# Two graph-attention layers on one core: the second layer's operand in quarters, part of its making on GpSimd, one more unit by DMA, one more comparison on VectorE

## The chip, the core and the metric

The kernel runs on one core of a Trainium2 chip: TensorE (matmuls, into PSUM), VectorE, ScalarE, GpSimd, the SyncE queue and 16 DMA engines. The metric is device microseconds of one execution; three runs of the kernel before gave 715.59, 717.24 and 720.25, median 717.24.

## What is computed

```python
def reference(x, adj, ...):                    # x 4096 x 128, adj 4096 x 4096 (0/1, one in 2048 set)
    h = maximum(layernorm(x), 0)
    x = x + L0(h, adj)                         # one head: softmax over neighbours of s_src + s_dst, times H
    h = maximum(layernorm(x), 0)
    return x + L1(h, adj)

def L1(x, adj, W, a, gamma, beta):             # 4 heads of 32
    h = (x @ W).reshape(N, 4, 32)
    e = si[:, :, None] + sj.T[None]            # si, sj: h times the two halves of a
    e = where(e > 0, e, 0.2 * e)
    attn = softmax(where(adj > 0, e, -9e15), axis=-1)
    out = einsum('nhm,mhd->nhd', attn, h).reshape(N, 128)
    return gamma * (out - mean) * rsqrt(var + 1e-5) + beta
```

## The kernel before

The first layer (to about 265 us) reads the adjacency, keeps it transposed in SBUF as `adjT` (one byte an entry) and writes the projected rows of the second layer to `hx`. The change is in the second layer.

exp(leakyrelu(si + sj)) is a product of a factor of the row and one of the column, with one pair of factors where si + sj > 0 ("near") and another elsewhere ("far"). So the second layer needs no exponentials of edges: it compares, masks with the adjacency, and multiplies 0/1 matrices with scaled rows. There are 4 heads `h` and 2 halves `g` of the nodes, eight **windows** (h, g) of 16 **units** (`NU`); a unit is 256 source nodes against 2048 targets, and takes 32 near and 32 far matmuls (`multiply`, L1417; the far ones count as an own step).

- *Comparison.* ScalarE compares the score row `srow[g]` with `nsj` (`compare_unit`, L684); of the units in `DVE_UNITS` it does one half and VectorE the other (`compare_second`, L1023). A unit lies in one of 8 slots (slots 0 to 5 in `arena_a`, 6 and 7 in `arena_b`), free again when the far step of the unit eight before is done (`rest_used`).
- *Mask.* VectorE ands the unit with the adjacency (`keep_near`, L1032): `q_made`.
- *Near step*, then the unit becomes its complement within the adjacency: by VectorE for the units in `FLIPPED` (`flip_far`, L1041), for the others by a DMA that adds the adjacency (GpSimd's queue, L536: it waits for `q_used`, signals `rest_in`). *Far step* after that.
- *Order on TensorE* (`PE_ORDER`): near 0 and 1 together (`near_first`), near 2 to 5, far 0, far 1, near 6, far 2, far 3, then near n and far n - 3 for n = 7 to 15, far 13, and far 14 and 15 together (`far_last`), bank by bank.
- *Operand.* `v1` holds the scaled rows of a head as three bf16 parts (high, middle, low). It is made in 8 chunks of 4 blocks by a chain: product on VectorE (`v1_product`, L371 and L373), high part on ScalarE (L392), remainder on VectorE (L380), middle on ScalarE (L397), low on VectorE (L385). The dictionary `V1_STARTS` spreads the chunks of head h over the pairs of units from the middle of window (h - 1, 1) into window (h, 0). Four buffers `prods` take the products.
- *End of a window.* In the next window, at its second pair (`jj` = 1), VectorE sums the eight PSUM banks into `res` (`sums`, L1053), where `near_first` waits for each bank (`bank_read`). At jj = 2 to 4 it scales and adds near and far, and divides (`fin_...`, L1067 to L1101); `fin_lone` makes rows for nodes without neighbours (`lone`).
- *Order by hand.* `pair(h, g, jj)` writes out VectorE's order of two units and what goes between; the loop behind L710 writes out ScalarE's. `at` counts pairs, 8 to a window.
- *SyncE* loads the score row for a window when the comparisons of the window two before are done, later `gam`, `bet` and the rows `o_x1_half` for the residual.
- *Tail.* GpSimd adds beta to those rows (L543, eight operations), then multiplies five of eight groups of normalised rows with gamma and adds (L549, L552). VectorE takes the last sums, `fin_...`, statistics (L1200, L327 to L335) and the other groups; SyncE stores.

Of the kernel before, what the change touches and what calls it, by code (L numbers as in the profile page):

```python
# [22 lines left out]
def gnn_two_layers(nc, x, adj, w_fc, b_fc, w_att, b_att, w1, a1, gamma, beta, out):  # L23
# [13 lines left out]
    N, D = x.shape  # L37
# [26 lines left out]
    with ctx:  # L64
# [6 lines left out]
        def part(arena, at, shape, dt):  # L71
# [10 lines left out]
            if len(shape) == 4:  # L82
# [17 lines left out]
        PRODS = 4  # L100
# [13 lines left out]
        NCH = NB // CH  # L114
        GROUPS = 2 * NB
# [19 lines left out]
        ident = sb("ident", [P, P], f32)  # L135
        ident_h = sb("ident_h", [P, P], f16)
        ones = sb("ones", [P, P], f32)
        wx1_hsum0 = sb("wx1_hsum0", [P, E1 + D], f32)
        wx1, hsum0 = wx1_hsum0[:, 0:E1], wx1_hsum0[:, E1:E1 + D]
        hsum1 = sb("hsum1", [P, HEADS, C1], f32)  # L140
        gam_bet = sb("gam_bet", [P, 2 * CH * C1], f32)
        gam, bet = gam_bet[:, 0:D], gam_bet[:, D:2 * D]
        agg_prod = sb("agg_prod", [P, 2 * CH * C1], f32)
        agg = agg_prod[:, 0:2 * C0].rearrange("p (k c) -> p k c", k=2)
        cent_hT = sb("cent_hT", [P, 4, D], f32)
        cent, hT = cent_hT[:, 0:2, :], cent_hT[:, 2:4, :]
        prods = [v.rearrange("p (j b c) -> p j b c", b=2, c=C1)
                 for v in (gam_bet[:, :], agg_prod[:, :], wx1_hsum0[:, 0:2 * CH * C1],
                           cent_hT[:, :, :].rearrange("p k d -> p (k d)")[:, 0:2 * CH * C1])]
# [23 lines left out]
        siT = [part(arena_d, 0, [P], f32)[0:HEADS * GB, :], hT[0:HEADS * GB, 1, :]]  # L173
# [94 lines left out]
        v1_made = sem("v1_made")  # L268
        v1_prod = sem("v1_prod")
# [67 lines left out]

        V1_STARTS = {c - 4: (0, c) for c in range(5, NCH)}
# [17 lines left out]
        def v1_chunk(h, c):  # L356

            js = slice(c * CH, (c + 1) * CH)
            prod4 = prods[(h * NCH + c) % PRODS]
            dst = v1[:, c * 2 * CH:(c + 1) * 2 * CH]  # L360
            return prod4, prod4.rearrange("p j b c -> p (j b) c"), dst, js

        def v1_product(dve, h, c):
            prod4, _, _, js = v1_chunk(h, c)
            m = h * NCH + c
            if m >= PRODS:
                dve.wait_ge(v1_made, m - PRODS + 1)
            elif m == PRODS - 1:
# [1146 lines left out]
```

## Time and profile before

| | us |
|---|---|
| median of three runs | 717.24 |
| the profiled execution: time | 717.72 |
| its span, first to last instruction | 715.8 |
| busy in the span: PE / VectorE / ScalarE / GpSimd | 618.3 / 574.6 / 517.0 / 122.7 |
| matmuls of the heads (L1417), first to last | 278.7 to 689.6 |

A row of the order of time tells when a run of instructions began (us from the start of the span), how long it took, the engine, the line, the operation, what it writes and reads, how many; in brackets how long the engine had been idle and what ended that. Matmul ends are modelled. A group of instructions tells shapes, count, busy us and mean ns of one.

### The profile page before, as it was taken

To read this page: it belongs to the slowest core of one execution; us is meant where nothing else is said; L and a number is where in the kernel's file an instruction comes from. 1 tells how busy PE (TensorE), PEld (TensorE's weight loads), DVE (VectorE), ACT (ScalarE), POOL (GpSimd) and SP (SyncE) were. 2 spreads that over 40 slices of the span, in tenths; PEclk is the share of its full clock that TensorE was granted. 3 is DMA by queue.
4 is the path that set the end of the run, shared out by engine and by line. 5 is a ranking of instruction groups with operands and counts; after the bars stand their busy time and mean duration, and the time that the engine had idled before them with its cause. 6 is when DMAs were issued, how large, how long until landed. Compare 5 with 4: busy or idle time off the path is not lost.

```text
span 715.8 us, 22925 instructions
## 1 busy us (share of the span) xinstructions
PE 618.3 (86%) x9998; PEld 535.4 (75%) x9998; DVE 574.6 (80%) x1043; ACT 517.0 (72%) x479; POOL 122.7 (17%) x150
## 2 busy tenths in 40 slices
PE   0899999999999962999898898997998998999750
PEld 0776666666666642999898898996998987999750
DVE  5884676564664546888999989999989999989988
ACT  1783655555465337999799897998997998997431
POOL 0000010100100110130221212212202302202474
PEclk9999999999999975899999999999999999999985
DMA  7883799998988022673892793866757927938622
GB/s 232 319 298 128 285 383 359 380 349 339 362 308 360 22 76 78 125 151 96 157 205 66 139 208 67 170 154 115 139 136 136 170 83 150 188 89 168 128 87 91
DMA packets 33632, 134.13 MB, mean 187 GB/s; under 512 B 3712, under 2 KB 12800, under 8 KB 24064
## 3 DMA queue, kind: packets, MB, share of 16 engines
q0 software_dynamic: 12672, 46.14, 34.3%
q1 hardware_dynamic: 20000, 86.19, 31.9%
q8 instruction: 79, 1.29, 0.7%
q10 hardware_dynamic: 864, 0.36, 0.2%
q14 instruction: 17, 0.14, 0.1%
HBM read 82.28 MB, written 4.26 MB: 121 GB/s over the span
## 4 chain that ended last, share of the span: by engine, by line
PE 46%; DVE 42%; ACT 5%; issue 4%; DMA 1%; SPq 0%; DVEq 0%; ACTq 0%
PE ps L1340 23%; PE ps L1417 16%; DVE arena_a L1032 9%; DVE arena_a L1023 6%; DVE arena_b L1053 4%; DVE arena_b L1032 4%; PE ps L1298 4%; DVE arena_a L1041 3%; ACT arena_a L684 3%; PE ps L1282 2%; DMA arena_b<-in_x_dram 1%; DVE arena_b L1041 1%; DVE arena_b L1023 1%; DVE arena_b L385 1%; DVE cent_hT L1200 1%
## 5 line engine op out<-in xcount | busy, mean ns | idle before, releaser
L1417 PE MATMUL ps<-arena_b,arena_a 128*128 128x99 bf16 x6144 | 293.7, 209 | 31.1 <-DVE arena_a L1032 25.7
L1417 PEld LDWEIGHTS ps<-arena_b,arena_a 128*128 128x128 fp8e4 x6144 | 282.0, 98 | 37.7 <-issue 17.0
L684 ACT ACTIVATE arena_a<-arena_a,nsj 128x2048 int8<-128x2048 f32 x136 | 263.1, 1994 | 20.3 <-PE ps L1417 19.1
L1340 PE MATMUL ps<-arena_b,adjT 128*128 128x388 bf16 x1024 | 174.4, 327 | 1.5 <-DVE arena_b L834 1.5
L1340 PEld LDWEIGHTS ps<-arena_b,adjT 128*128 128x128 fp8e4 x1024 | 99.0, 97 | 67.8 <-issue 1.8
L1032 DVE TENSOR_TENSOR arena_a<-arena_a,adjT 128x1024 uint32<-128x1024 uint32 x96 | 116.1, 1219 | 15.6 <-ACT arena_a L684 9.8
L570 ACT ACTIVATE adjT<-ps 128x1024 uint16<-128x1024 uint16 x64 | 62.4, 1020 | 84.4 <-PE ps L1298 84.3
L1417 PE MATMUL ps<-arena_b 128*128 128x99 bf16 x2048 | 101.7, 209 | 10.5 <-DVE arena_b L1032 10.2
L536 POOL DMA_DIRECT2D arena_a<-adjT x72 | 64.9, 901 | 261.1 <-PE ps L1417 261.1
L1417 PEld LDWEIGHTS ps<-arena_b 128*128 128x128 fp8e4 x2048 | 95.1, 98 | 11.7 <-issue 5.9
L684 ACT ACTIVATE arena_b<-arena_a,nsj 128x2048 int8<-128x2048 f32 x48 | 93.3, 1995 | 0.2
L780 DVE TENSOR_SCALAR arena_a<-arena_a 128x2048 fp8e4<-128x2048 int32 x48 | 58.5, 1220 | 21.9 <-DMA arena_a<-in_adj_dram 18.7
L1023 DVE TENSOR_SCALAR arena_a<-arena_a,nsj 128x2048 int8<-128x2048 f32 x56 | 71.9, 1284 | 0.0
L517 POOL TENSOR_TENSOR bd<-bd,hx 128x128 f32<-128x128 f32 x32 | 14.8, 464 | 249.4 <-ACT hx L655 245.1
L1032 DVE TENSOR_TENSOR arena_b<-arena_b,adjT 128x1024 uint32<-128x1024 uint32 x32 | 44.4, 1387 | 2.2 <-ACT arena_b L684 0.6
L926 DVE RECIPROCAL rstd<-std 128x2 f32<-128x2 f32 x16 | 2.6, 165 | 47.6 <-ACT std L638 47.6
L578 ACT ACTIVATE arena_a<-arena_a,columns 128x2048 fp8e4<-128x2048 int32 x16 | 32.1, 2005 | 9.5 <-DMA arena_a<-in_adj_dram 9.5
L1298 PEld LDWEIGHTS ps<-ident_h,arena_a 128*128 128x128 f16 x512 | 31.4, 98 | 5.5 <-DVE arena_a L780 1.4
L1298 PE MATMUL ps<-ident_h,arena_a 128*128 128x128 f16 x512 | 34.2, 219 | 1.1 <-ACT adjT L570 1.1
L1053 DVE TENSOR_REDUCE arena_b<-ps 128x132 f32<-128x396 f32 x64 | 31.2, 560 | 2.0 <-PE ps L1417 2.0
L1041 DVE TENSOR_TENSOR arena_a<-arena_a,adjT 128x1024 uint32<-128x1024 uint32 x24 | 28.6, 1219 | 2.3 <-PE ps L1417 2.3
L536 POOL DMA_DIRECT2D arena_b<-adjT x16 | 16.4, 1027 | 63.3 <-PE ps L1417 63.3
(161 smaller groups left out, 464.5 us busy)
## 6 DMA issues: line engine op xcount, KB each, us to landing
arena_a<-in_adj_dram SPq DMA_DIRECT2D x64, 1024.0 KB, 6.9
arena_a<-adjT POOLq DMA_DIRECT2D x72, 512.0 KB, 6.0
arena_a<-si_rows SPq DMA_DIRECT2D x8, 1024.0 KB, 6.9
arena_b<-adjT POOLq DMA_DIRECT2D x16, 512.0 KB, 5.0
arena_b<-in_x_dram SPq DMA_DIRECT2D x4, 512.0 KB, 7.2
arena_b<-in_x_dram SPq DMA_DIRECT2D x16, 128.0 KB, 5.2
x_rows<-arena_b SPq DMA_DIRECT2D x16, 128.0 KB, 2.3
arena_a<-x_rows SPq DMA_DIRECT2D x2, 1024.0 KB, 6.9
```

The lines of the kernel that those rows point to most:

```text
L536: pool.dma_start(unit_u16[slot(u)], adj_word[:, n, g * HALF:(g + 1) * HALF], accum_op=ALU.add).then_inc(rest_in[slot(u)], 16)
L570: nc.scalar.activation(to, of, ACT.Copy, scale=KEEP, bias=KEEP_HALVES if q else KEEP_SIGNS).then_inc(adj_kept, 1)
L578: nc.scalar.activation(mask[0], stage[0], ACT.Sign, bias=neg_half[:, :], saturate=False).then_inc(masked_act, 1)
L684: last = nc.scalar.activation(unit_i8[slot(u)][:, :, p], srow[g], ACT.Sign, scale=-1.0, bias=nsj[:, h, jj * 4 + 2 * k + p:jj * 4 + 2 * k + ...
L780: nc.vector.tensor_scalar(mask[q], stage[q], 0.0, -0.5, ALU.is_gt, ALU.add, saturate=False).then_inc(masked, 1)
L1023: nc.vector.tensor_scalar(unit_i8[slot(u)][:, :, 1], srow[g], nsj[:, h, j:j + 1], float(ONE), ALU.is_gt, ALU.mult).then_inc(cmp_dve, 1)
L1032: nc.vector.tensor_tensor(unit_u32[slot(u)], unit_u32[slot(u)], adjacency(g, jj, k), ALU.bitwise_and).then_inc(q_made, 1)
L1041: nc.vector.tensor_tensor(unit_u32[slot(u)], unit_u32[slot(u)], adjacency(g, n // 2, n % 2), ALU.bitwise_xor).then_inc(rest_made, 1)
L1053: nc.vector.tensor_reduce(res[:, 2 * n:2 * n + 2].rearrange("p a b c -> p (a b) c"), ps_acc[:, n, 0:4 * W1].rearrange("p (a s c) -> p a c ...
L1298: last = nc.tensor.transpose(ps_words[hf][:, a * P:(a + 1) * P], mask_words[q][:, a * P:(a + 1) * P], ident_h[:, :])
L1340: last = nc.tensor.matmul(ps_l0[s % 2][B % 2], adj_f8[:, J // 2, B * P:(B + 1) * P, J % 2], v0[:, J, :], start=(J == 0), stop=(J == NB - 1))
L1417: return nc.tensor.matmul(ps_acc[:, n // 2, at:at + W1], unit_f8[slot(u)][:, n * P:(n + 1) * P, p], v1[:, group].rearrange("q s c -> q (s ...
```

## The change

- `v1` is made in four quarters of 8 blocks (`v1_quarter`); the products use two buffers. Tables of their own place each step. Products 0 and 1 of heads 1 to 3 run on GpSimd beside the sums of window (h - 1, 0), product 2 beside those of (h - 1, 1), product 3 on VectorE. Quarter 0 of head 0 is made on VectorE alone, in halves.
- Rows for lone nodes are made on GpSimd, behind these products. All of it stands in GpSimd's program order behind the window's last adjacency addition, and waits for the first sum.
- Unit 13 leaves `FLIPPED`: its far form is made by a DMA addition. Unit 10 joins `DVE_UNITS`.
- Near and far are scaled in one operation (`fin_factors`).
- The score-row load, and the loads of the residual rows, wait for far 13 too (`rest_used`).
- On ScalarE, the second compare of head 0 goes ahead of the copies.

```diff
-        DVE_UNITS = (1, 3, 5, 7, 9, 11, 12, 13, 15)
+        DVE_UNITS = (1, 3, 5, 7, 9, 10, 11, 12, 13, 15)
-        FLIPPED = (1, 3, 13, 14, 15)
-        FIN_STEPS = 7
+        FLIPPED = (1, 3, 14, 15)
+        FIN_STEPS = 5
...
+        V1_PRODUCTS = {0: (0, 2), 2: (0, 3)}
+        V1_HIGHS = {1: (0, 1), 2: (0, 2), 4: (0, 3)}
+        V1_RESTS = {1: (0, 1), 2: (0, 2), 4: (0, 3)}
+        V1_MIDDLES = {2: (0, 1), 3: (0, 2), 5: (0, 3)}
+        V1_LOWS = {2: (0, 1), 3: (0, 2), 5: (0, 3)}
+        EARLY_MIDDLES = [2]
         for h in range(1, HEADS):
-            for c in range(NCH):
-                V1_STARTS[(2 * h - 1) * PAIRS + 2 + c] = (h, c)
+            at = (2 * h - 1) * PAIRS
+            V1_HIGHS.update({at + 5: (h, 0), at + 7: (h, 1), at + 10: (h, 2), at + 11: (h, 3)})
+            V1_RESTS.update({at + 5: (h, 0), at + 7: (h, 1), at + 10: (h, 2), at + 11: (h, 3)})
+            V1_MIDDLES.update({at + 6: (h, 0), at + 9: (h, 1), at + 11: (h, 2), at + 12: (h, 3)})
+            V1_LOWS.update({at + 6: (h, 0), at + 9: (h, 1), at + 11: (h, 2), at + 12: (h, 3)})
+            V1_PRODUCTS[at + 10] = (h, 3)
...
+        def v1_product(eng, waiter, h, q):
+            prod4, _, _ = v1_quarter(q)
+            js = slice(q * QB, (q + 1) * QB)
+            if h * NQ + q >= 2:
+                waiter.wait_ge(v1_made, h * NQ + q - 1)
+            waiter.wait_ge(exps_made, 4 if q else 2)
             bd_h = bd[:, h, js, :]
+            eng.tensor_copy(prod4[:, :, :, DH], bd_h)
             rows = hx[:, js, h * DH:(h + 1) * DH]
+            eng.tensor_tensor(prod4[:, :, :, 0:DH], rows.unsqueeze(2).to_broadcast([P, QB, 2, DH]),
+                              bd_h.unsqueeze(3).to_broadcast([P, QB, 2, DH]), ALU.mult)\
                 .then_inc(v1_prod, 1)
...
+            def row_free(w):
+                sp.wait_ge(cmp_act, (w + 1) * NU)
+                sp.wait_ge(cmp_dve, (w + 1) * DVE_CMPS)
+                sp.wait_ge(rest_used, w * NU + NU - 2 + 2)
+            for w in range(2, 2 * HEADS):
+                row_free(w - 2)
+                rows(w // 2, w % 2)
...
             for g in range(2):
-                sp.wait_ge(cmp_act, (2 * HEADS - 1 + g) * NU)
-                sp.wait_ge(cmp_dve, (2 * HEADS - 1 + g) * DVE_CMPS)
+                row_free(2 * HEADS - 2 + g)
...
+            def summing(h, g):
+                pool.wait_ge(bank_read, (2 * h + g + 1) * BANKS + 1)
+            def rows_for_lone(h, g):
+                if h + g > 0:
+                    pool.wait_ge(head_out, 2 * h + g)
+                nc.gpsimd.tensor_tensor(lone_rows, lone[:, g * GB:(g + 1) * GB].unsqueeze(2).to_broadcast([P, GB, DH]),
+                                        hsum1[:, h:h + 1, 0:DH].to_broadcast([P, GB, DH]), ALU.mult)\
+                    .then_inc(lone_made, 1)
+            for h in range(HEADS):
+                for g in range(2):
+                    for n in range(NU):
+                        if n not in FLIPPED:
+                            add_adjacency(h, g, n)
+                    summing(h, g)
+                    if g == 0 and h < HEADS - 1:
+                        v1_product(nc.gpsimd, pool, h + 1, 0)
+                        v1_product(nc.gpsimd, pool, h + 1, 1)
+                    if g == 1 and h < HEADS - 1:
+                        v1_product(nc.gpsimd, pool, h + 1, 2)
+                    rows_for_lone(h, g)
             pool.wait_ge(gb_in, 32)
...
-            for c in range(1, 4):
-                v1_high(act, 0, c)
             compare_unit(0, 0, 0, 1)
-            for c in range(1, 4):
-                v1_middle(act, 0, c)
-            v1_high(act, 0, 4)
-            v1_middle(act, 0, 4)
...
+            def fin_factors(h, g):
                 dve.wait_ge(bank_read, (2 * h + g + 2) * BANKS)
                 dve.wait_ge(exps_made, 4)
+                factors = ac[:, h, :, g * GB:(g + 1) * GB].rearrange("p k n -> p n k")
+                nc.vector.tensor_tensor(res, res, factors.unsqueeze(3).to_broadcast([P, GB, 2, C1]), ALU.mult)\
+                    .then_inc(fin_steps, 1)
...
                 if before and jj == 1:
                     sums(*before)
-                    first_rest(at - 2)
-                    product(at - 1)
+                    if g == 0:
+                        v1_low(dve, *V1_LOWS[at])
...
                 if at == 0:
-                    first_chunk()
+                    first_quarter()
+                if at == 2:
+                    v1_low(dve, *V1_LOWS[at])
                 take(1)
+                if at == 0:
+                    second_half()
+                    v1_product(nc.vector, dve, 0, 1)
...
+                if at in V1_LOWS and at > 2 and jj > 1:
+                    v1_low(dve, *V1_LOWS[at])
                 if before and jj == 2:
-                    low(at - 5)
-                    product(at - 1)
-                    fin_near(*before)
+                    fin_factors(*before)
+                if at in V1_RESTS:
+                    v1_first_rest(dve, *V1_RESTS[at])
```

## Rows read from the trace of the kernel before

**Rows 1.** Windows (1, 1) and (2, 0): bounds, length, busy us of each engine, clock, DMA
```profile
434.47:484.10 49.63, 48.55 (x1075) 47.86 (x1072) 48.61 (x68) 45.47 (x34) 10.92 (x11) 1.00 0.69 141
484.10:534.86 50.76, 46.34 (x1009) 45.23 (x1009) 47.07 (x60) 48.54 (x31) 10.21 (x11) 1.00 0.67 137
```
**Rows 2.** Order of time, TensorE: near 15 (476.83, 528.35, 577.13), near 6 (501.22, 549.98)
```profile
476.83 1.58 PE L1417 MATMUL ps<-arena_b 128*128 128x99 bf16 x32
...
501.22 1.60 PE L1417 MATMUL ps<-arena_b 128*128 128x99 bf16 x32 [1.86 <-DVE arena_b L1032]
...
528.35 1.58 PE L1417 MATMUL ps<-arena_b 128*128 128x99 bf16 x32
...
549.98 1.61 PE L1417 MATMUL ps<-arena_b 128*128 128x99 bf16 x32 [0.61 <-DVE arena_b L1032]
...
577.13 1.58 PE L1417 MATMUL ps<-arena_b 128*128 128x99 bf16 x32
```
**Rows 3.** Order of time, VectorE: first sums of window (2, 0), then into (2, 1)
```profile
484.02 3.90 DVE L1053 TENSOR_REDUCE arena_b<-ps 128x132 f32<-128x396 f32 x8
...
529.97 1.23 DVE L1041 TENSOR_TENSOR arena_b<-arena_b,adjT 128x1024 uint32<-128x1024 uint32 x1 [1.64 <-PE ps L1417]
...
534.78 3.90 DVE L1053 TENSOR_REDUCE arena_b<-ps 128x132 f32<-128x396 f32 x8
...
548.71 1.22 DVE L1032 TENSOR_TENSOR arena_b<-arena_b,adjT 128x1024 uint32<-128x1024 uint32 x1
```
**Rows 4.** Groups of instructions by form, VectorE, from 320 us on
```profile
L1023 DVE TENSOR_SCALAR arena_a<-arena_a,nsj 128x2048 int8<-128x2048 f32 x49 | 62.9, 1284 | 0.0
...
L1067 DVE TENSOR_TENSOR arena_b<-arena_b,arena_d 128x528 f32<-128x528 f32 x8 | 5.7, 707 | 0.0
...
L1085 DVE TENSOR_TENSOR arena_b<-lone,hsum 128x512 f32<-128x512 f32 x8 | 5.5, 685 | 0.0
...
L380 DVE TENSOR_TENSOR gam_bet<-gam_bet,arena_b 128x264 f32<-128x264 f32 x6 | 2.6, 426 | 0.0
...
L373 DVE TENSOR_TENSOR gam_bet<-hx,bd 128x256 f32<-128x256 f32 x6 | 2.5, 420 | 0.0
```
**Rows 5.** Order of time, start of head 0: ScalarE, then TensorE's near 6 and near 15
```profile
274.04 0.43 ACT L392 ACTIVATE arena_b<-agg_prod 128x264 bf16<-128x264 f32 x1 [2.02 <-DVE agg_prod L373]
...
275.19 2.00 ACT L684 ACTIVATE arena_a<-arena_a,nsj 128x2048 int8<-128x2048 f32 x1
...
281.22 11.45 ACT L684 ACTIVATE arena_a<-arena_a,nsj 128x2048 int8<-128x2048 f32 x6
...
298.90 1.60 PE L1417 MATMUL ps<-arena_b 128*128 128x99 bf16 x32
...
327.74 1.58 PE L1417 MATMUL ps<-arena_b 128*128 128x99 bf16 x32
```
**Rows 6.** Order of time, window (3, 1): VectorE, GpSimd, TensorE
```profile
671.50 6.49 DVE L1032 TENSOR_TENSOR arena_b<-arena_b,adjT 128x1024 uint32<-128x1024 uint32 x1
671.65 5.24 POOL L543 TENSOR_TENSOR arena_a<-arena_a,gam_bet 128x512 f32<-128x512 f32 x4
...
678.05 2.85 PE L1417 MATMUL ps<-arena_b 128*128 128x99 bf16 x32 [3.05 <-DVE arena_b L1032]
```
**Rows 7.** Stretch by window: near unit 14 of window (3, 1), columns as in rows 1
```profile
677.80:680.70 2.90, 2.65 (x33) 2.65 (x34) 2.79 (x4) 0.00 (x0) 0.00 (x0) 0.50 0.19 34
```
**Rows 8.** Order of time, last sums and tail: GpSimd and VectorE
```profile
684.89 5.08 POOL L543 TENSOR_TENSOR arena_a<-arena_a,gam_bet 128x512 f32<-128x512 f32 x4 [7.99 <-DMA arena_a<-x_rows]
...
687.18 3.91 DVE L1053 TENSOR_REDUCE arena_b<-ps 128x132 f32<-128x396 f32 x8 [2.05 <-PE ps L1417]
...
691.79 1.76 DVE L1071 TENSOR_TENSOR arena_b<-arena_b,arena_d 128x528 f32<-128x528 f32 x1
...
700.38 3.19 DVE L1200 BATCH_NORM_STATS2 cent_hT<-hx 128x6 f32<-128x128 f32 x16
```
**Rows 9.** The adjacency additions of L536, from issue to landing
```profile
DMA to landing us min/median/max: 4.5/5.8/9.4
```

More of the change, by code:

```diff
@@ L114, in gnn_two_layers @@
         NCH = NB // CH
+        QB = 8
+        NQ = NB // QB
         GROUPS = 2 * NB
@@ L354, in times_added, with v1_quarter @@
             return len([v for v in added if v <= u and slot(v) == slot(u)])
[L356 to L368, printed above, removed]
-                dve.wait_ge(exps_made, 4)
+        def v1_quarter(q, js=slice(0, QB)):
+            prod4 = prods[q % 2][:, js]
+            dst = v1[:, 2 * (q * QB + js.start):2 * (q * QB + js.stop)]
+            return prod4, prod4.rearrange("p j b c -> p (j b) c"), dst
@@ L466, in _ @@
             first_rows(1)
-            with sp.Fori(1, HEADS) as h:
-                for g in range(2):
-                    wait_value(sp, cmp_act, h * (2 * NU) + (g + 1 - 2) * NU)
-                    wait_value(sp, cmp_dve, h * (2 * DVE_CMPS) + (g + 1 - 2) * DVE_CMPS)
-                    rows(h, g)
-            sp.wait_ge(v1_made, HEADS * NCH)
+            def row_free(w):
[5 more added lines that the diff above has]
+                rows(w // 2, w % 2)
+            sp.wait_ge(v1_made, HEADS * NQ)
             for to, vector in ((gam, gamma), (bet, beta)):
@@ L531, in _, with add_adjacency @@
                 sums(s)
-            for u in added:
-                h, g, n = u // (2 * NU), u // NU % 2, u % NU
+            def add_adjacency(h, g, n):
+                u = (2 * h + g) * NU + n
                 pool.wait_ge(q_used, u + 3)
@@ L1168, in pair @@
                     flip_far(h, g, 2 * jj - 3)
+                if at in V1_LOWS and at > 2 and jj > 1:
+                    v1_low(dve, *V1_LOWS[at])
                 if before and jj == 2:
-                    low(at - 5)
-                    product(at - 1)
-                    fin_near(*before)
-                if at == 0:
-                    for c in range(1, 4):
-                        v1_first_rest(dve, 0, c)
-                if not before or jj != 1:
-                    first_rest(at - 2)
-                if before and jj == 2:
-                    fin_far(*before)
+                    fin_factors(*before)
+                if at in V1_RESTS:
+                    v1_first_rest(dve, *V1_RESTS[at])
                 if before and jj == 3:
                     fin_den(*before)
-                    fin_lone(*before)
-                if at == 0:
-                    for c in range(1, 4):
-                        v1_low(dve, 0, c)
-                    v1_first_rest(dve, 0, 4)
-                if at == 1:
-                    v1_low(dve, 0, 4)
-                if not before or jj != 1:
-                    low(at - 4)
-                if not before or jj > 1:
-                    product(at)
+                if at in V1_PRODUCTS:
+                    v1_product(nc.vector, dve, *V1_PRODUCTS[at])
                 if before and jj == 3:
```

138 lines of the change are left out of this document (60 added, 78 removed).

## The prediction

> **What bounds the kernel now.** I read the page's engine table, then the table by window of the attention heads, TensorE's order of time, and VectorE's order of time at one window boundary; last the start of the heads and the tail. A window (h, g) is one head and one half of the nodes; eight of them fill about 289 to 687 us.
>
> One step (near or far of one unit, 32 matmuls) takes 1.43 us: from near 6 to near 15 TensorE does 19 steps in 528.35 - 501.22 = 27.13 us, and again in 577.13 - 549.98 = 27.15 us [rows 2]. So a window of 32 steps costs 45.7 us gapless, and in both windows the whole loss lies between the end of near 15 and the start of near 6 of the next window, where 12 steps (17.14 us) stand. At the boundary into (2, 0) that stretch takes 501.22 - 478.26 = 22.96 us (5.8 lost), into (2, 1) 549.98 - 529.78 = 20.20 us (3.06 lost) [rows 2]. VectorE is 47.1 to 48.6 us busy in windows of 49.6 to 50.8 us, ScalarE 45.5 to 48.5 [rows 1]: no engine has room, but the bound is the boundary.
>
> There a chain on VectorE sets the time: the flip of unit 15 waits 1.64 us for TensorE to be done with it, then come unit 1, unit 2, the eight sums (534.78 to 538.7), units 3, 4, 5, two flips, the closing arithmetic, and unit 6, which starts at 548.71 and lets TensorE go on at 549.98 [rows 2, 3]. Only what is put into or taken out of this chain counts in a window.
>
> **The change, term by term.** (Sums against the profiled run: span 715.8, time 717.7; that is 0.5 above the median.)
>
> *Start of head 0.* ScalarE today waits 2.02 us for the four-block products before compare unit 1, which starts at 275.19 although ScalarE was free at 272.02, and its unit 2 starts only at 281.22, because copies that wait for VectorE stand in between [rows 5]. After the change unit 1 goes straight on at about 272.1 and unit 2 follows at 274.1: 7.1 us earlier. Units 2 to 5 took 11.45 us; with one quarter copy and one early middle (0.7 each, scaled from 264 elements at 0.43) unit 5 is ready at about 287, where it was 292.7. Unit 6 takes 3.8 more behind another copy (291.5); VectorE needs two flips, one remainder, one product and the mask behind unit 5, and reaches unit 6 at 292.5, so near 6 goes at 293.8 where it went at 298.90: 5.1 us. From there to near 15 today loses 28.84 - 27.14 = 1.7 us [rows 5], mostly to four-block operands; I take 1.2 back. **-6.3**; bounds 0 (VectorE's four serial steps on half quarters cost what they free) and -8.8 (7.1 + 1.7).
>
> *Windows (h, 0), three of them.* Ahead of the sums two operations of 264 go: the sums start 484.02 - 478.26 = 5.76 us after near 15 there, 534.78 - 529.78 = 5.0 in (2, 1), where none stand [rows 2, 3]: -0.75. Between sums and unit 6 stood six operations of 264 or 256 elements (0.43) and two of 528 (0.71), 4.0 us; now there are two of 528, one of 512 (0.69) and one multiply of 1056, at most 1.3 by starts (twice 528 less one start): 3.4 [rows 4]. So -0.6. The lone rows, 0.69 on VectorE today, stood behind unit 6: 0. Later in the window the added compare (1.28) and three quarter operations lie in VectorE's remaining room (50.8 - 47.1 = 3.7 us [rows 1]); their cover is thin, and if it is gone they cost up to 1.3 a window. **3 x -1.35 = -4.0**; bounds -2 and +1.3 each.
>
> *Windows (h, 1) of heads 0 to 2.* On VectorE one product (0.42 [rows 4]) and the second factor multiply's start go: -0.5. Against it, GpSimd now does, from the first sum on, two products of 512, two small copies and the lone rows. Its nearest row is four operations of 512 in 5.24 us, 1.31 each [rows 6]; with copies of about 0.25 (an estimate: a fifth of such an operation), 3 x 1.31 + 0.5 = 4.4 us. It starts some 0.7 us into the sums, which take 3.9 [rows 3], so 1.2 us hang over. What that costs is shown at 671.50: a two-input VectorE operation that takes 1.22 takes 6.49 while GpSimd's four operations run, and ends when they end [rows 6]. Sums are not touched: eight in 3.91 us beside GpSimd's additions of 684.89 [rows 8]. So the compare of unit 3, next on VectorE, starts 1.2 late, and unit 6 with it. The compare has one input; no row here has one beside GpSimd, so its block is between 0 and 1.2, and the mask behind it has two inputs. I take 1.2. **3 x (+1.2 - 0.5) = +2.1**; bounds -0.5 and, with GpSimd at twice the price, +5.1 each. In (h, 0) one product and the lone rows are 3.0 us and stay beside the sums.
>
> The Trainium skill (SBUF — State Buffer, "Who interferes with whom") states that a VectorE operation with two SBUF inputs or in a two-port mode is shut out by a GpSimd operation for its whole length, while a reduction never is. By that rule the compare is shut out too if it runs in the two-port mode, and the sum stays; if it were free, each (h, 1) would lose less. The trace agrees for the mask and the sums (6.49 against 1.22; 3.91 for eight), shows nothing for the compare, and differs in one point: the mask was held over four GpSimd operations, not one.
>
> *Unit 13 by DMA.* A flip (1.22) leaves the end of the window, where VectorE has room: 0. The transfer must land before far 13: five steps, 7.15 us, after near 13, less 0.5 to issue. Landings are 4.5 / 5.8 / 9.4 us [rows 9]; the median fits with 0.9 to spare, a late one costs up to 2.7. The score-row load of 1 MB, which would delay it, moves past far 13; it then runs 7 us beside far_last and near_first, its end touching the next window's first addition, which is needed a little after VectorE is. 0; bound +0.5 a window. The tenth comparison takes 2 us a window off ScalarE, which was not last: 0.
>
> *Window (3, 1).* GpSimd's first four additions of beta stood at 671.65 and held the mask of unit 14 for 5.27 us; TensorE waited 3.05 us, and then ran 32 matmuls in 2.85 us against 1.6 at a granted clock of 0.50, its 1.2 GHz level [rows 6, 7]. GpSimd now reaches those additions only behind the first sum of the last window, so both go, and one product: **-4.8**; bounds -3 and -5.5.
>
> *Tail.* The same move brings a debt. Let S be the first sum of the last window (687.18 before). From S + 0.7 GpSimd does the lone rows, all eight additions (today over at S + 2.8 [rows 8]), then eight operations of gamma for the first half: 17 x 1.31 = 22.3 us, so it is busy to about S + 25 with VectorE's turns between. VectorE's closing operations have two inputs and wait: already today one of 0.7 takes 1.76, and the statistics behind them start at 700.38 = S + 13.2 [rows 4, 8]. Now the first factor multiply gets in only where GpSimd pauses, between its fourth and fifth addition (S + 7) or behind the eighth (S + 12); five such operations in turn with GpSimd's end at S + 19 to S + 20.6. The statistics (3.2) pass beside GpSimd as they did, but the seven small steps behind them (about 1 us alone) wait again until GpSimd is done, about S + 26 where they ended near 13.2 + 3.2 + 1 = S + 17.4. S + 26.2 less S + 17.4: **+8.8**. If every GpSimd operation lets one VectorE operation in, the closing operations end near S + 12, and the same small steps wait until S + 24.4: still +7. Bounds +2 (they are let through) and +10.
>
> Sum: -6.3 - 4.0 + 2.1 - 4.8 + 8.8 = **-4.2**, span 711.6, time 713.5, and 713.0 beside the median.
>
> **Rivals.**
>
> *The tail costs little.* If the small steps and closing operations are not held (the 17 GpSimd operations then only end late), the tail costs +2 and the change is worth 11.0: 706. For it: small operations may slip in between. Against it: operations of 0.7 were held for 1.1 us today. 0.18.
>
> *GpSimd's products cost more (slower than before).* Rows of 32 with two repeated operands have no row; at 2.6 us a product, (h, 1) hangs over 2.6 more and (h, 0) 1.1, and the next window's first addition is issued later too: 3 x 3.7 = +11, that is 724. It decides from 1.4 us more a head on (4.2 / 3). Against it: gamma's repeated rows cost the same 1.3. 0.14.
>
> *The start gains nothing*, because VectorE, with eight blocks in one piece, is what is late there instead of ScalarE: the quarter then frees what it costs, and the sum is +2.1: 719. 0.15.
>
> **How the numbers follow.** The forecast holds 0.53, its own range 709.5 to 717. Two runs of this kernel can be told apart at about 1%, 7.2 us. Faster by more than that takes the first rival and the lower edge of the forecast: 0.26. Slower by more (above 724.4): half of the GpSimd rival and some of late transfers and thin cover together: 0.12. The rest 0.62. For 8 in 10 the range leaves out the outer half of each of the two far rivals: 705 to 721.
>
> **What would show it.** Start: near 6 of head 0 near 294, ScalarE's unit 2 near 274. Windows: near 15 to near 15 about 50.2 and 49.5 us (51.5 and 48.8 before); a compare of unit 3 of 2.5 us beside GpSimd in (h, 1) would bear out the block, one of 1.28 would refute it. No mask of 6 us in (3, 1). Tail: first sum to end of span 37 us (28.6 before), closing operations spread over 15 us. A far 13 that waits for its DMA, or VectorE without a pause in (h, 0), would make it wrong upwards; a tail near 30 us, downwards.

## The result, and the profile after

The changed kernel takes 705.88 us (median of 4 runs, 705.43 to 706.61), the kernel before 718.29 (four runs, the three above and one more): ratio 0.9836, 95% interval 0.9816 to 0.9856. It is faster by 1.6%; forecast were 713.0 us and most likely a difference under 1%. It lies just inside the range given, at its lower edge. The profiled execution's span is 703.6 us against 715.8, that is -12.2 us where the sum said -4.2. The page of the changed kernel begins so; the third line is the chain that ended last, shares by engine:

```profile
span 703.6 us, 22794 instructions
...
PE 615.2 (87%) x9998; PEld 531.7 (76%) x9998; DVE 562.0 (80%) x949; ACT 498.0 (71%) x439; POOL 151.5 (22%) x184
...
PE 61%; DVE 30%; ACT 3%; issue 3%; DMA 1%; SPq 0%; DVEq 0%; ACTq 0%
```

In the kernel before, that last line reads:

```profile
PE 46%; DVE 42%; ACT 5%; issue 4%; DMA 1%; SPq 0%; DVEq 0%; ACTq 0%
```

VectorE's share of the chain has fallen, TensorE's risen. Where the 12.2 us are is read from TensorE's order of time, by the marks of the prediction: near 6 of head 0 (292.52), near 15 of every window (319.67, 516.69, 564.99, 615.20, 665.00). These rows answer to [rows 2, 5, 6]:

```profile
285.28 1.62 PE L1421 MATMUL ps<-arena_b,arena_a 128*128 128x99 bf16 x32 [1.32 <-DVE arena_b L393]
...
292.52 1.61 PE L1421 MATMUL ps<-arena_b 128*128 128x99 bf16 x32 [0.26 <-DVE arena_b L1061]
...
319.67 1.58 PE L1421 MATMUL ps<-arena_b 128*128 128x99 bf16 x32
...
516.69 1.58 PE L1421 MATMUL ps<-arena_b 128*128 128x99 bf16 x32
...
564.99 1.58 PE L1421 MATMUL ps<-arena_b 128*128 128x99 bf16 x32
...
615.20 1.58 PE L1421 MATMUL ps<-arena_b 128*128 128x99 bf16 x32
...
656.38 5.89 PE L1421 MATMUL ps<-arena_b,arena_a 128*128 128x99 bf16 x128 [1.32 <-DVE arena_a L1061]
...
665.00 1.58 PE L1421 MATMUL ps<-arena_b 128*128 128x99 bf16 x32
```

In the kernel before, near 15 of (3, 0) stood at 628.64 and that of (3, 1) at 682.29, and VectorE's first reduction for the heads, which the change does not touch, at 264.69; it is at 264.12 after, so 0.57 us lie ahead of the heads. The whole account, in us (forecast beside it):

| stretch | before | after | difference | forecast |
|---|---|---|---|---|
| up to the first reduction for the heads | 264.69 | 264.12 | -0.57 | 0 |
| from there to near 15 of (0, 0) | 63.05 | 55.55 | -7.50 | -6.3 |
| three windows (h, 1), near 15 to near 15 | 48.78 each | 48.30 each | -1.4 | +2.1 |
| three windows (h, 0) | 51.52 each | 50.21 each | -3.9 | -4.0 |
| window (3, 1) | 53.65 | 49.80 | -3.9 | -4.8 |
| near 15 of (3, 1) to the first sum | 4.89 | 4.89 | 0 | 0 |
| first sum to the end (tail) | 28.62 | 33.71 | +5.1 | +8.8 |

The windows (h, 1) were to lose by GpSimd's new work. VectorE's and GpSimd's order of time at the boundary into (2, 1), which answers to [rows 3, 4]:

```profile
523.12 3.90 DVE L1082 TENSOR_REDUCE arena_b<-ps 128x132 f32<-128x396 f32 x8
526.93 1.28 DVE L1052 TENSOR_SCALAR arena_a<-arena_a,nsj 128x2048 int8<-128x2048 f32 x1
...
523.74 0.21 POOL L379 COPY late<-bd 128x16 f32<-128x16 f32 x1 [9.97 <-DVE arena_b L1082]
523.89 1.04 POOL L381 TENSOR_TENSOR late<-hx,bd 128x512 f32<-128x512 f32 x1
524.89 0.20 POOL L379 COPY cent_hT<-bd 128x16 f32<-128x16 f32 x1
525.04 1.04 POOL L381 TENSOR_TENSOR cent_hT<-hx,bd 128x512 f32<-128x512 f32 x1
526.05 1.04 POOL L555 TENSOR_TENSOR spare<-lone,hsum 128x512 f32<-128x512 f32 x1
```

Two products, two copies and the lone rows take 523.74 to 527.09, 3.35 us: they end with the sums (527.02), and the compare of unit 3 starts on time and takes its 1.28 us. A product of 512 with both inputs repeated costs 1.04 us, cheaper than the nearest row's 1.31.

The tail after, VectorE first, then GpSimd (answers to [rows 8]):

```profile
669.89 3.91 DVE L1082 TENSOR_REDUCE arena_b<-ps 128x132 f32<-128x396 f32 x8 [2.05 <-PE ps L1421]
673.83 1.34 DVE L1097 TENSOR_TENSOR arena_b<-arena_b,arena_d 128x1056 f32<-128x1056 f32 x1
675.20 1.65 DVE L1102 TENSOR_TENSOR arena_b<-arena_b 128x528 f32<-128x528 f32 x1
...
681.44 3.19 DVE L1206 BATCH_NORM_STATS2 cent_hT<-hx 128x6 f32<-128x128 f32 x16
...
685.36 1.13 DVE L332 TENSOR_SCALAR mv<-cent_hT 128x16 f32<-128x16 f32 x1
...
689.01 5.37 DVE L1247 SCALAR_TENSOR_TENSOR hx<-hx,mv,late 128x128 f32<-128x128 f32 x4
694.42 3.10 DVE L1254 SCALAR_TENSOR_TENSOR arena_a<-hx,rstd,arena_a 128x128 f32<-128x128 f32 x4
...
671.57 12.18 POOL L576 TENSOR_TENSOR arena_a<-arena_a,late 128x512 f32<-128x512 f32 x8
...
695.59 1.26 POOL L585 TENSOR_TENSOR arena_a<-hx,arena_a 128x512 f32<-128x512 f32 x1
```

and the same row scalings in the kernel before:

```profile
705.32 1.14 DVE L1243 SCALAR_TENSOR_TENSOR hx<-hx,mv,gam_bet 128x128 f32<-128x128 f32 x4
706.49 2.15 DVE L1250 SCALAR_TENSOR_TENSOR arena_a<-hx,rstd,arena_a 128x128 f32<-128x128 f32 x4
```

From the first sum S to the statistics it is 11.55 us after, 13.20 before: the closing operations do meet the eight additions, but they are let in between them (one of 0.70 takes 1.65), and there are two fewer. The small steps end at S + 18.05 (17.39 before). The loss stands behind them: the row scalings and the last two operations take 12.1 us (689.01 to 701.07) where they took 7.95 (705.32 to 713.27), since GpSimd, held up by the additions, is at gamma without a pause until 696.85. Before it had the first half's gamma done at 702.82 and stood idle until 707.17.

### The profile page after: what moved, and what is told of

Its sections match the earlier page's. It is cut to its first block, busy times and chain, and to the rows that moved or that the text cites. A ratio compares the mean times of both kernels' runs of the same rounds, so it can differ in the third digit from the quotient of the medians.

```text
span 703.6 us, 22794 instructions
## 1 busy us (share of the span) xinstructions
PE 615.2 (87%) x9998; PEld 531.7 (76%) x9998; DVE 562.0 (80%) x949; ACT 498.0 (71%) x439; POOL 151.5 (22%) x184
## 4 chain that ended last, share of the span: by engine, by line
PE 61%; DVE 30%; ACT 3%; issue 3%; DMA 1%; SPq 0%; DVEq 0%; ACTq 0%
PE ps L1421 31%; PE ps L1344 24%; DVE arena_a L1061 5%; DVE arena_a L1052 4%; DVE arena_b L1082 4%; PE ps L1302 4%; DVE arena_a L1070 3%; PE ps L1286 2%; ACT arena_a L717 2%; DMA arena_b<-in_x_dram 1%; DVE arena_b L1061 1%; DVE arena_b L1097 1%; DVE arena_b L1070 1%; DVE hx L1247 1%; DVE cent_hT L1206 1%
## 5 line engine op out<-in xcount | busy, mean ns | idle before, releaser
L717 ACT ACTIVATE arena_a<-arena_a,nsj 128x2048 int8<-128x2048 f32 x128 | 245.6, 1992 | 20.7 <-PE ps L1421 19.4
L1061 DVE TENSOR_TENSOR arena_a<-arena_a,adjT 128x1024 uint32<-128x1024 uint32 x96 | 115.9, 1219 | 12.4 <-ACT arena_a L717 5.6
L546 POOL DMA_DIRECT2D arena_a<-adjT x80 | 76.6, 957 | 155.5 <-PE ps L1421 155.5
L1052 DVE TENSOR_SCALAR arena_a<-arena_a,nsj 128x2048 int8<-128x2048 f32 x64 | 82.5, 1289 | 0.0
L1061 DVE TENSOR_TENSOR arena_b<-arena_b,adjT 128x1024 uint32<-128x1024 uint32 x32 | 39.1, 1221 | 2.0 <-DVE arena_b L1052 0.5
L1070 DVE TENSOR_TENSOR arena_b<-arena_b,adjT 128x1024 uint32<-128x1024 uint32 x16 | 19.6, 1225 | 16.5 <-PE ps L1421 16.5
```

Source lines behind the costliest of these rows:

```text
L546: pool.dma_start(unit_u16[slot(u)], adj_word[:, n, g * HALF:(g + 1) * HALF], accum_op=ALU.add).then_inc(rest_in[slot(u)], 16)
L717: last = nc.scalar.activation(unit_i8[slot(u)][:, :, p], srow[g], ACT.Sign, scale=-1.0, bias=nsj[:, h, jj * 4 + 2 * k + p:jj * 4 + 2 * k + ...
L1052: nc.vector.tensor_scalar(unit_i8[slot(u)][:, :, 1], srow[g], nsj[:, h, j:j + 1], float(ONE), ALU.is_gt, ALU.mult).then_inc(cmp_dve, 1)
L1061: nc.vector.tensor_tensor(unit_u32[slot(u)], unit_u32[slot(u)], adjacency(g, jj, k), ALU.bitwise_and).then_inc(q_made, 1)
L1070: nc.vector.tensor_tensor(unit_u32[slot(u)], unit_u32[slot(u)], adjacency(g, n // 2, n % 2), ALU.bitwise_xor).then_inc(rest_made, 1)
```

## Experiments

**ScalarE's order at the start, alone.** The kernel before, with ScalarE's half of unit 1 ahead of the high copies and the whole of unit 2 ahead of the middle ones:

```diff
+            compare_unit(0, 0, 0, 1)
             for c in range(1, 4):
                 v1_high(act, 0, c)
-            compare_unit(0, 0, 0, 1)
+            compare_unit(0, 0, 1, 0)
...
-                        if at > 0:
+                        if at > 1:
```

> The kernel before with one change: at the start of head 0 ScalarE does compare unit 1 ahead of the three high parts, and unit 2 ahead of the three middle parts. Theory (ScalarE's order at the start is what made head 0 late): ScalarE's compare of unit 2 starts near 275.5 us instead of 281.2, near 15 of head 0 comes 4 to 6 us earlier, and so does the end: about 713 where the kernel before has 718. Rival (the quarters, a shorter chain on VectorE, brought it): under 1 us.

Measured: 714.38 us, ratio 0.9945 (0.9924 to 0.9967). ScalarE, then TensorE's near 15 of head 0:

```profile
271.64 1.99 ACT L684 ACTIVATE arena_a<-arena_a,nsj 128x2048 int8<-128x2048 f32 x1
...
274.91 3.88 ACT L684 ACTIVATE arena_a<-arena_a,nsj 128x2048 int8<-128x2048 f32 x2
...
323.71 1.58 PE L1418 MATMUL ps<-arena_b 128*128 128x99 bf16 x32
```

Near 15 comes 4.0 us earlier than in [rows 5], 3.7 of them behind the first reduction (264.41 here). So the order alone is about half of the 7.5 us; the other half comes with the rest of the change there, the quarters. How it divides among fewer copies, earlier middles and VectorE's half quarters was not tried.

**The beta additions late, alone.** The kernel before, with one wait ahead of them:

```diff
             pool.wait_ge(gb_in, 32)
+            pool.wait_ge(bank_read, 2 * HEADS * BANKS + 1)
```

> The kernel before with one change: GpSimd's eight additions of beta wait for the first of the last sums. Theory (the additions held the mask in the last window, and behind the sums they lengthen the tail): no mask over 2 us in the last window, its near 15 comes about 4 us earlier, the stretch from first sum to the end of the span grows from 28.6 by about 5 us; the time within 1.5 us of before. Rival A (the long mask had another cause): a mask of 6 us remains. Rival B (the tail is free): 4 us faster.

Measured: 718.52 us, ratio 1.0009 (0.9993 to 1.0025). VectorE's mask of unit 14 and its first sum:

```profile
671.18 1.22 DVE L1033 TENSOR_TENSOR arena_b<-arena_b,adjT 128x1024 uint32<-128x1024 uint32 x1
...
682.29 3.91 DVE L1054 TENSOR_REDUCE arena_b<-ps 128x132 f32<-128x396 f32 x8 [2.05 <-PE ps L1418]
```

The mask of 6.49 us [rows 6] is one of 1.22, the first sum comes 4.9 us earlier (0.3 of that lies ahead of the window), and the tail is 716.0 - 682.29 = 33.7 us, 5.1 longer. This one move has both the gain of (3, 1) and a debt of the tail as large as the changed kernel's, and they cancel. The debt is spread otherwise here: the small steps end at S + 20.0, 2.6 us later than before (S is the first sum), and the row scalings and the last two operations take 10.1 us, 2.2 more.

**Half of the beta additions early.** The changed kernel, with the first four additions back ahead of the wait for the sums, and the second four as they are:

```diff
+                    if (h, g) == (HEADS - 1, 1):
+                        add_beta(range(NOG // 2))
                     summing(h, g)
...
+            add_beta(range(NOG // 2, NOG))
```

> The changed kernel with GpSimd's first four additions of beta put ahead of its wait for the last sums (behind the addition for unit 13). Theory (GpSimd's operations and VectorE's take turns, and GpSimd's queue sets the tail): the two flips beside them wait at most 1.3 us each, far_last at most 0.5 us late, the tail 3 to 5 us shorter than 33.7: about 702 where the changed kernel has 705.9. Rival (several GpSimd operations in a row shut VectorE out for all their length, as the mask of 6.49 us suggests): the flip of unit 14 takes over 4 us, TensorE waits 2 to 4 us, and the gain is under 1.5 us.

Measured: 704.74 us, ratio 0.9815 (0.9792 to 0.9838); span 701.9. The tail is 31.7 us, 2.0 shorter, where 3 to 5 were expected. VectorE and GpSimd:

```profile
661.60 1.23 DVE L1066 TENSOR_TENSOR arena_b<-arena_b,adjT 128x1024 uint32<-128x1024 uint32 x1
...
664.06 2.21 DVE L1075 TENSOR_TENSOR arena_b<-arena_b,adjT 128x1024 uint32<-128x1024 uint32 x1
...
662.09 7.51 POOL L564 TENSOR_TENSOR arena_a<-arena_a,late 128x512 f32<-128x512 f32 x4
...
674.94 6.16 POOL L564 TENSOR_TENSOR arena_a<-arena_a,late 128x512 f32<-128x512 f32 x4 [3.02 <-DMA arena_a<-x_rows]
```

The flip of unit 14 beside the early additions takes 2.21 us in place of 1.22, and TensorE loses nothing by it. The mask of unit 15 at 661.60, which is under way when the first of the four starts, keeps its 1.23 us. The second four wait 3.02 us for the residual rows, and so fall on the closing operations again. The gain, 1.1 us by the medians, has the size that the rival gave, but not its cause.

**The products back on VectorE.** The changed kernel, products 0 to 2 of heads 1 to 3 behind VectorE's sums:

```diff
-                    if g == 0 and h < HEADS - 1:
-                        v1_product(nc.gpsimd, pool, h + 1, 0)
-                        v1_product(nc.gpsimd, pool, h + 1, 1)
...
+                    if g == 1 and h < HEADS - 1:
+                        v1_product(nc.vector, dve, h + 1, 0)
+                        v1_product(nc.vector, dve, h + 1, 1)
```

> The changed kernel with the products of heads 1 to 3 all on VectorE, behind the same sums; GpSimd keeps the lone rows. Theory (the chain on VectorE from the sums to unit 6 sets the window, and GpSimd does the products for nothing beside the sums): two products of about 0.7 in each (h, 1), one in each (h, 0) of the first heads: windows 49.7 and 50.9 where they are 48.3 and 50.2, together about +6 us. Rival (VectorE had room there): under +1.5 us.

Measured: 713.27 us, ratio 0.9929 (0.9906 to 0.9951). Near 15 to near 15 is 50.12 us in (2, 1) and 50.98 in (2, 0), against 48.30 and 50.21: 1.8 us for two products and 0.8 for one, about their own 0.85 each with the copy; 7.4 us in all, where 6 were expected. Beside the sums they are free.

**GpSimd anywhere.** The changed kernel without the wait for the first sum (but for (0, 0) and (3, 1)):

```diff
-                    summing(h, g)
+                    if (h, g) in ((0, 0), (HEADS - 1, 1)):
+                        summing(h, g)
```

> The changed kernel, but GpSimd no longer waits for the first of VectorE's sums before its products and lone rows, except in windows (0, 0) and (3, 1); it then runs them as soon as its last addition of adjacency rows is issued and the head output allows. Theory (VectorE and GpSimd mostly take turns, and VectorE has 0.7 and 1.6 us of waits in the stretch before the sums, so work of 3.4 us that lies earlier is mostly swallowed): 705.9 within 3 us. Rival (the place beside the sums is what makes the products free; elsewhere each microsecond of GpSimd is taken from VectorE): near 15 to near 15 grows by 1 to 3.5 us in each of six windows, 712 to 727.

Measured: 708.04 us, ratio 0.9854 (0.9825 to 0.9883); span 704.8. GpSimd now does its products from 514.12 on, beside VectorE's masks and flips:

```profile
514.29 2.15 POOL L381 TENSOR_TENSOR late<-hx,bd 128x512 f32<-128x512 f32 x1
...
518.97 1.70 DVE L1071 TENSOR_TENSOR arena_b<-arena_b,adjT 128x1024 uint32<-128x1024 uint32 x1 [1.43 <-PE ps L1422]
```

A product takes 2.15 us there (1.04 beside sums) and a flip 1.70 (1.23), and near 15 to near 15 grows by 0.47 us in (1, 1) and (2, 1), where two products lost their place, and by nothing in (h, 0): VectorE's waits beside the last two flips swallow the rest. The place beside the sums is worth 1 to 2 us in all (span +1.2, median +2.2); that the products are off VectorE is the larger part.

**Work that hangs over the sums.** The changed kernel, the lone rows computed three times:

```diff
+                for m in range(2):
+                    nc.gpsimd.tensor_tensor(lone_rows, lone[:, g * GB:(g + 1) * GB].unsqueeze(2).to_broadcast([P, GB, DH]),
+                                            hsum1[:, h:h + 1, 0:DH].to_broadcast([P, GB, DH]), ALU.mult)\
+                        .then_inc(more, 1)
```

> The changed kernel with two more repetitions of the lone-rows multiply in each window on GpSimd (1.05 us each, 16 in all; nothing else is changed), so that GpSimd's work beside the sums grows from 3.35 to about 5.5 us in (h, 1) and ends some 2.3 us behind the sums, in (h, 0) about 1.1 us behind them. Theory of the prediction (whatever hangs over the sums holds VectorE's next operation, and unit 6 with it): (h, 1) windows 1.5 to 2.3 us longer, (h, 0) about 0.8, the tail 2.1; together 9 to 12 us, near 716; the compare of unit 3 takes more than 1.28 us. Rival (a compare has one input and is not held, and the masks behind it only take turns): the compare stays at 1.28, windows grow by at most 0.5 each, the total by 2 to 6 us (708 to 712).

Measured: 715.83 us, ratio 0.9961 (0.9944 to 0.9977), as the theory gave. (2, 1) takes 49.80 us (+1.5, the low end of the theory), (2, 0) 51.08 (+0.9), the tail is 1.9 longer. VectorE, then GpSimd:

```profile
532.74 1.28 DVE L1058 TENSOR_SCALAR arena_a<-arena_a,nsj 128x2048 int8<-128x2048 f32 x1
534.12 3.87 DVE L1067 TENSOR_TENSOR arena_a<-arena_a,adjT 128x1024 uint32<-128x1024 uint32 x2
...
531.85 3.07 POOL L557 TENSOR_TENSOR spare<-lone,hsum 128x512 f32<-128x512 f32 x2
535.00 1.91 POOL L561 TENSOR_TENSOR spare<-lone,hsum 128x512 f32<-128x512 f32 x1
```

The price came out, but not in the place that was named: the compare keeps its 1.28 us, and GpSimd's operation beside it is the longer one (3.07 us for two); the two masks then take 3.87 us where they took 2.36. So what hangs over is paid by VectorE's next operations with two inputs, not by the compare, from which the prediction took the whole of its 1.2 us. What failed first in it is the length of GpSimd's work.

**The score-row load as early as before.** The changed kernel without the wait on far 13:

```diff
-                sp.wait_ge(rest_used, w * NU + NU - 2 + 2)
```

> The changed kernel without the wait that holds the score-row load of the window after next until far 13 is done; the load then goes out once the comparisons that read the rows are done, as before the change. Theory (the 1 MB load shares the DMA engines with unit 13's transfer, which now has a deadline at far 13, five steps behind near 13): far 13 waits 1 to 3 us in six windows, 712 to 724. Rival (the load has long started or ended where unit 13's transfer goes): no change, 705.9 within 1.5 us.

Measured: 733.9 us, ratio 1.019 (1.0141 to 1.024); 28 us more than the changed kernel and dearer than the theory's 724. TensorE at far 13 of (2, 0), SyncE's load and GpSimd's issue of unit 13's transfer, and a stretch of the table by window (columns as in rows 1):

```profile
532.66 2.85 PE L1420 MATMUL ps<-arena_b,arena_a 128*128 128x99 bf16 x32 [3.97 <-DMA arena_a<-adjT]
...
521.36 0.32 SPq L461 DMA_DIRECT2D arena_a<-si_rows  x1
...
521.92 0.86 POOL L545 DMA_DIRECT2D arena_a<-adjT  x1 [1.99 <-PE ps L1420]
...
533.00:536.00 3.00, 3.00 (x44) 3.00 (x42) 0.00 (x0) 0.39 (x1) 0.00 (x0) 0.57 0.00 0
```

The load is issued 0.56 us ahead of unit 13's transfer; the transfer is there for far 13 only at 532.66, 10.7 us after its issue. TensorE waits 3.97 us, and its next 32 matmuls take 2.85 us where 1.6 is usual: the granted clock is 0.57 in that stretch, mostly the 1.2 GHz level, as after the wait of [rows 6, 7]. That adds 1.25 us, a third, to the price of the wait. The line taken out also holds the two loads of the residual rows: they now go out at 628.25 and 683.24, and the waits of 3.99 and 3.85 us at far 13 of (3, 0) and (3, 1) stand behind them, not behind a score row.

**Unit 13 flipped again**, and **nine comparisons**, both in the changed kernel:

```diff
-        FLIPPED = (1, 3, 14, 15)
+        FLIPPED = (1, 3, 13, 14, 15)
```

> The changed kernel with unit 13 back among the flipped units: VectorE turns its near rows into far ones (one more 1.22 us operation at each window's end) and no transfer goes for it. Theory (VectorE has 1.2 to 1.3 us waits just behind, where it stands idle for TensorE between the flips of units 14 and 15, so the operation is hidden): 705.9 within 1.5 us. Rival (VectorE's end of window sets the boundary): near 15 to near 15 about 1 us longer in seven windows, 711 to 714.

```diff
-        DVE_UNITS = (1, 3, 5, 7, 9, 10, 11, 12, 13, 15)
+        DVE_UNITS = (1, 3, 5, 7, 9, 11, 12, 13, 15)
```

> The changed kernel with nine comparisons a window on VectorE in place of ten: unit 10 goes back to ScalarE whole, which then compares 2 us more a window, and VectorE 1.28 us less. Theory (neither engine was last there): 705.9 within 1 us. Rival (ScalarE, now holding two units in a row in that stretch, is late for unit 11 or 12): up to 1 us a window, 708 to 713.

Measured: 706.49 us, ratio 0.9842 (0.9814 to 0.9871), and 704.90 us, ratio 0.9821 (0.9793 to 0.9849). Unit 13's flip is hidden either way. Nine comparisons leave windows (h, g) up to (3, 0) at 48.30 and 50.21 us as they were, but shorten (3, 1) from 49.80 to 48.46, and TensorE's wait of 1.32 us at 656.38 is gone. In order of time its 192 matmuls then run through:

```profile
652.34 8.85 PE L1421 MATMUL ps<-arena_b,arena_a 128*128 128x99 bf16 x192
```

So "neither engine was last" fails in one window: the tenth comparison is free except where the statistics of the first half (3.18 us on VectorE) have taken its room.

**Pauses between the beta additions.** The kernel before, each addition waiting for the one ahead:

```diff
             for n in range(NOG):
+                if n > 0:
+                    pool.wait_ge(o_xbeta, n)
```

> The kernel before, with each of the eight additions of beta on GpSimd waiting for the one ahead of it to be finished, as its other single operations do; nothing else is changed. In the kernel before, the mask of unit 14 in (3, 1) started 0.15 us ahead of the first of four such additions and took 6.49 us, till the fourth ended; where VectorE and GpSimd met later, they took turns. Theory (VectorE is let in when GpSimd's instruction stream pauses to wait, not at the end of each instruction): the mask takes 2.4 to 3 us and near 15 of (3, 1) comes about 3 to 4 us earlier; total 713 to 715.5. Rival (the length of the hold does not hang on GpSimd's own waits): the mask stays near 6.5 us, 717 to 718.5.

Measured: 715.95 us, ratio 0.9971 (0.9954 to 0.9988). VectorE and GpSimd in (3, 1):

```profile
671.99 2.85 DVE L1034 TENSOR_TENSOR arena_b<-arena_b,adjT 128x1024 uint32<-128x1024 uint32 x1
674.76 2.30 DVE L1025 TENSOR_SCALAR arena_b<-arena_a,nsj 128x2048 int8<-128x2048 f32 x1
...
672.15 8.24 POOL L545 TENSOR_TENSOR arena_a<-arena_a,gam_bet 128x512 f32<-128x512 f32 x4
```

The mask, again started 0.16 us ahead of the first addition, takes 2.85 us in place of 6.49, and the four additions 8.24 in place of 5.24: they take turns. Near 15 comes 3.0 us earlier (679.32); of that 2.3 reach the first sum, since later operations now take turns too. The total lies between the theory's range and the rival's; the mask decides for the theory.

**The second four additions by DMA.** The kernel with half of the additions early, and the other half done by four accumulating transfers on GpSimd's queue:

```diff
-            add_beta(range(NOG // 2, NOG))
+            pool.wait_ge(o_x1[1], 16)
+            for k in range(4):
+                pool.dma_start(o_x1_half[1][:, k * (GB // 4):(k + 1) * (GB // 4)],
+                               bet[:, :].unsqueeze(1).to_broadcast([P, GB // 4, D]),
+                               accum_op=ALU.add).then_inc(beta_in, 16)
```

> The kernel with the first four beta additions early, and besides the second four left out of GpSimd: four accumulating transfers on its queue add beta to the second half of the residual rows (the same sums, made by the DMA). Theory (the rest of the tail's debt is the turns that VectorE's closing operations take with these four additions): closing operations near their own 0.7 to 1.3 us, statistics of the last half 2 to 3 us earlier; first sum to end 28.5 to 30 us (31.7 with the first four early, 33.7 in the changed kernel), total 701 to 703.5. Rival (issuing the four transfers and waiting for them costs GpSimd and the last groups as much): first sum to end 31 to 34, total 704 to 708.

Measured: 712.17 us, ratio 0.9921 (0.9895 to 0.9946): a miss in the total, dearer than the rival's 708 too. VectorE and GpSimd:

```profile
677.65 3.19 DVE L1218 BATCH_NORM_STATS2 cent_hT<-hx 128x6 f32<-128x128 f32 x16
...
675.07 1.33 POOL L586 DMA_DIRECT2D arena_a<-late  x1 [3.46 <-DMA arena_a<-x_rows]
679.67 1.29 POOL L586 DMA_DIRECT2D arena_a<-late  x1 [3.27 <-issue]
```

With GpSimd out of the way the statistics start at S + 7.8 (S = 669.89) where they started at S + 11.5, so the turns do cost VectorE 3.8 us. But the four transfers are issued some 4.6 us apart (the last at 688.84), gamma, behind them in the queue, starts at 689.62, and VectorE waits 10.50 us for the last transfer.

**What helped, together.** Half of the additions early, nine comparisons, and in the tail gamma of the first half ahead of the second four additions (this last move alone is shown, against the kernel with half of the additions early):

```diff
-            add_beta(range(NOG // 2, NOG))
...
+                if n == POOL_GROUPS[0]:
+                    add_beta(range(NOG // 2, NOG))
```

> What helped, together: the first four beta additions early, nine comparisons on VectorE, and in the tail GpSimd does the gamma operations of the first half ahead of the second four beta additions, since those waited 3.02 us for the residual rows. Theory (each saves what it saved alone, 1.1 and 1.0 us, and the 3.02 us wait is filled, of which VectorE's last operations, held beside GpSimd, get 1 to 2 us back): 701.5 to 703.5, first sum to end about 30 us (31.7 with the early additions alone). Rival (VectorE's last operations wait for the second four additions instead, which now end later): first sum to end 32 to 34 us, 703.5 to 706.

Measured: 703.05 us (median of 5 runs), ratio 0.9788 (0.9763 to 0.9814), against 0.9836 for the change; span 699.5, first sum (668.97) to end 30.5 us. The row scalings are back at the duration that they had in the kernel before:

```profile
689.01 1.14 DVE L1254 SCALAR_TENSOR_TENSOR hx<-hx,mv,late 128x128 f32<-128x128 f32 x4
690.18 2.15 DVE L1261 SCALAR_TENSOR_TENSOR arena_a<-hx,rstd,arena_a 128x128 f32<-128x128 f32 x4
```

## Why the prediction was wrong

The sum missed by 8.0 us: 3.5 in the windows (h, 1), 3.7 in the tail, 1.8 at the start (0.57 of it ahead of the heads), and 1.0 the other way in (3, 1).

*Windows (h, 1).* The failed step is the price of GpSimd's work: "Its nearest row is four operations of 512 in 5.24 us, 1.31 each", so 4.4 us and 1.2 of them hanging over. It is 3.35 us, nothing hangs over, and of the term +1.2 - 0.5 only the -0.5 is left (-0.48 measured). The mechanism was right, though not its place: two operations more bring +1.5 in (2, 1), paid by the masks and not by the compare. Work that ends with the sums costs nothing, so the lower price took the whole of the +1.2 away; the forecast price came from one row of another form. The rival with dearer products is refuted by the same rows.

*Tail.* Right that the late additions bring a debt, right in its cause (moved alone, in the kernel before, they make 5.1 us too); wrong in size and place. "VectorE's closing operations ... wait", with GpSimd shutting them out until it pauses, did not happen: VectorE is let in after each addition, statistics start at S + 11.55, near the S + 12 of the prediction's own alternative. "the same small steps wait until S + 24.4" failed too: they end at S + 18.05. No row of the kernel before had these steps beside GpSimd's arithmetic: there they run from 703.61 on, and GpSimd had stood idle since 702.82. The debt is instead in a step that the prediction left as it was, the row scalings, +4.1 us. The first rival named about the measured total, 706, in part by luck: it was right that the small steps slip in, but it gave the tail +2, 3.1 too little, and that was made up by the windows (h, 1) and the start.

*Start.* Right in mechanism, low in size: near 6 stands at 292.52 (293.8 forecast, 0.57 of the difference ahead of the heads), and from there to near 15 it is 27.15 us, the gapless time, where I had left 0.5. The rival in which nothing is gained is refuted; VectorE is indeed late for one step (the wait of 1.32 us at 285.28), which does not use up the gain.

*Windows (h, 0)*: -1.31 each against -1.35. *Window (3, 1)*: the mask's hold is gone as forecast (4.6 us of the window by the kernel with only that move, 49.08 against 53.65), but the tenth comparison, priced at 0, gives 1.3 back there. The prediction had that price, "up to 1.3 a window", for a cover that runs out, and looked for the room in (h, 0), not in the one window with the statistics in it. *Unit 13 and the load*: 0 as forecast, and the load's place is what makes it 0; left where it was, it costs 28 us.

The Trainium skill (SBUF — State Buffer, "Who interferes with whom") states that of a GpSimd operation that reads SBUF and a VectorE operation with two SBUF inputs the one that starts first has the shared ports for its whole instruction, and that a reduction never waits for them. The tail agrees (1.65 us for an operation of 0.70; eight sums in 3.91 us beside GpSimd). The mask of 6.49 us, which by its record started first and was yet held over four additions, does not; the prediction, which gave the rule without the words on who starts first, saw only that it was four and not one. By that rule alone the closing operations would have been priced at one turn each, as they came out; the prediction took the exceptional row for the general one.

What stays open: why that mask is held over all four. (The prediction read that it "ends when they end"; the additions end at 676.89 and the mask at 677.99, so it is held for about their whole length and then does most of its own 1.22 us.) It hangs on GpSimd running on without a wait of its own (2.85 us with waits). But in the tail the additions have no waits either, and there VectorE got its turns. Nor is every operation held that is under way when GpSimd starts: with half of the additions early, a mask that starts 0.49 us ahead of four additions without waits keeps its 1.23 us (661.60 and 662.09). The mask of 6.49 us was only 0.15 us ahead, and its record begins 0.08 us before the mask ahead of it ends (670.36 + 1.22); whether so small a lead is what matters was not tried.

## What to carry to other kernels

Work put on GpSimd beside reductions from PSUM was free here as long as it ended with them, so measure its own operation form before pricing an overhang, and leave a margin. Where work is moved off one wait and onto an idle engine's queue, follow that queue to its end: where the eight additions stood, the tail had lost 0.7 us by the end of the small steps; what they pushed on cost 4.1 more, 19 us after the first sum, beside the row scalings. A transfer that replaces an operation needs its deadline compared with every large load that is issued just ahead of it, and a shared engine's spare room is to be looked for in the fullest window, not in the usual one.

## What the runs showed of the hardware

- GpSimd's price differed with the operands' form: 512 elements took 1.04 us with both inputs repeated, 1.27 with one repeated (beta, beside the sums [rows 8]) and 1.26 with none (the addition at 695.59). Why was not tried.
- One VectorE operation that meets four additions of GpSimd took 6.49 us when they ran on, and 2.85 when each waited for the one before; the additions took 5.24 and 8.24 us.
- Four accumulating transfers of 256 KB, issued one behind the other on GpSimd's queue with repeated rows as their source, started 4.6 us apart (675.07, 679.67, 684.24, 688.84), where an addition takes 1.3 us; the operation behind the last started 0.8 us after it (689.62).
- With the early score-row load, five waits of TensorE at far 13, of 3.45 to 4.00 us, were each followed by 32 matmuls in 2.85 us (granted clock 0.57 in the stretch shown); behind the wait of 1.32 us at 656.38, 128 matmuls took their usual 5.89 us.
- A compare with one SBUF input was lengthened beside GpSimd too: 2.30 us against 1.28, where each addition waited for the one before. With the lone rows computed three times it kept its 1.28, and GpSimd's operation beside it was the longer one.
